# Attention and routed experts: value projection spread between the first maxima chunks, a second query layout, reciprocals on GpSimd

**Profile.** How to read it: one execution, slowest core, us unless ns; L and a number is a source line. 1 busy time by engine, 2 the same in 40 slices (tenths; PEclk the granted TensorE clock), 3 DMA queues, 4 the chain that set the end, 5 groups by cost and what they waited for, 6 DMA issues and landing times.

```text
span 2987.9 us, 98091 instructions
## 1 busy us (share of the span) xinstructions
PE 2891.8 (97%) x26610; PEld 1162.4 (39%) x26610; DVE 2553.6 (85%) x2663; ACT 2377.5 (80%) x4498; POOL 628.7 (21%) x1576
## 2 busy tenths in 40 slices
PE   6989999999999999999999999999999999999998
PEld 3413333333333333333333333333333333278887
DVE  5689999999999999999999999999999999421111
ACT  5259999999999999999899999999999999912222
POOL 0012222222222222222111111111111111124443
PEclk9879999999999999999999999999999999999999
DMA  6313333333333333333333333333333323265554
GB/s 196 84 34 58 59 63 63 63 63 63 63 63 63 63 63 63 63 63 60 58 62 63 63 63 63 63 63 63 63 63 63 62 60 64 66 230 211 200 204 146
DMA packets 311452, 246.63 MB, mean 83 GB/s; under 512 B 249841, under 2 KB 286967, under 8 KB 293239
## 3 DMA queue, kind: packets, MB, share of 16 engines
q1 hardware_dynamic: 303770, 229.91, 34.4%
q0 software_dynamic: 7648, 16.29, 1.7%
HBM read 186.77 MB, written 27.04 MB: 72 GB/s over the span
## 4 chain that ended last, share of the span: by engine, by line
PE 46%; DVE 30%; issue 12%; POOL 5%; SPq 4%; POOLq 1%; DMA 1%; DVEq 0%; ACT 0%; ACTq 0%
DVE chunk_max L814 28%; PE pv L530 15%; PE st L503 14%; PE ring L613 5%; PE st L624 5%; PE ring L512 2%; PE ring L473 2%; SPq L353 2%; POOL v_unit L947 2%; PE ring L589 1%; PE st L446 1%; DMA o_in<-pv_sb 1%; POOLq L63 1%; SPq L377 1%; SPq L337 1%
## 5 line engine op out<-in xcount | busy, mean ns | idle before, releaser
L693 ACT ACTIVATE big<-st 128x512 f32<-128x512 f32 x4096 | 2191.7, 599 | 273.8 <-PE st L503 187.0
L814 DVE TENSOR_REDUCE chunk_max<-ring 128x1 f32<-128x1024 f32 x2048 | 2362.0, 1213 | 19.6 <-PE ring L512 8.0
L512 PE MATMUL ring<-keys,queries 48*128 48x512 f16 x4096 | 1306.2, 394 | 17.5 <-DVE chunk_max L814 15.4
L530 PE MATMUL pv<-big,v_unit 128*32 128x256 f32 x16384 | 1287.6, 392 | 30.0 <-POOL v_unit L947 28.7
L503 PE MATMUL st<-queries,keys 51*128 51x512 f16 x4096 | 1265.5, 382 | 5.1 <-ACT big L693 0.5
L503 PEld LDWEIGHTS st<-queries,keys 51*128 51x128 f16 x4096 | 312.5, 93 | 913.7 <-issue 864.1
L530 PEld LDWEIGHTS pv<-big,v_unit 128*32 128x32 f32 x16384 | 340.0, 108 | 684.3 <-issue 675.0
L512 PEld LDWEIGHTS ring<-keys,queries 48*128 48x128 f16 x4096 | 389.8, 111 | 102.8 <-issue 59.0
L974 POOL TENSOR_TENSOR o_pairs<-o_in 128x256 f32<-128x256 f32 x128 | 93.6, 731 | 1317.5 <-DMA o_in<-pv_sb 1317.5
L713 ACT ACTIVATE big<-ring,b_sb 128x256 f32<-128x256 f32 x184 | 77.1, 471 | 241.2 <-PE ring L613 241.2
L613 PE MATMUL ring<-v_unit,v_all 128*128 128x256 f32 x736 | 162.8, 379 | 0.5 <-DVE x_sb L908 0.5
(11 more groups left out here) (97 smaller groups left out, 789.9 us busy)
## 6 DMA issues: line engine op xcount, KB each, us to landing
keys<-k_parts SPq DMA_DIRECT2D x256, 256.0 KB
v_all<-w SPq DMA_DIRECT2D x46, 1024.0 KB, 6.1
keys<-k_parts SPq DMA_DIRECT2D x256, 128.0 KB
o_in<-pv_sb SPq DMA_DIRECT2D x1024, 32.0 KB, 2.1
queries<-q_parts SPq DMA_DIRECT2D x256, 32.0 KB
queries<-max_parts SPq DMA_DIRECT2D x384, 1.0 KB
x_sb<-x SPq DMA_DIRECT2D x4, 1024.0 KB, 9.5
xn_rows<-wide SPq DMA_DIRECT2D x4, 1024.0 KB, 4.6
```

The costliest lines, as they stand in the source:

```text
L512: ins = nc.tensor.matmul(ring[:, c % 2, half, :], queries[0:SPLIT_ROWS, t, qt:QB:QT], keys[0:SPLIT_ROWS, t, kc * KCHUNK + half * 512:kc * ...
L530: last = nc.tensor.matmul(pv[c:c + VCOL, lo:hi], v_unit[:, t, j, :], probs[:, j % PBUFS, lo:hi], start=(j < 4 and lo == 0), stop=(j >= KT ...
L693: nc.scalar.activation(probs[:, j % PBUFS, :], st[:, j % STBUFS, :], ACT.Exp, scale=0.25).then_inc(st_taken, 1)
L814: nc.vector.tensor_reduce(chunk_max[:, t, c // NKC, c % NKC:c % NKC + 1], ring[:, c % 2, :, :].rearrange("p a b -> p (a b)"), axis=X_AXIS, ...
```

**Starting point.**

| | before |
|---|---|
| time, median of 3 runs | 2993.77 us (2991.33 to 2995.56) |
| profiled execution: its own time, span | 2989.75 us, 2987.9 us |
| mean granted TensorE clock | 0.986 |
| TensorE (PE) busy | 2891.8 us, 97% |
| VectorE (DVE) busy | 2553.6 us, 85% |
| ScalarE (ACT) busy | 2377.5 us, 80% |
| GpSimd (POOL) busy | 628.7 us, 21% |
| chain that ended last | PE 46%, DVE 30%, issue 12%, POOL 5%, SP queue 4% |
| maxima chunk on VectorE (L814) | 2048, 1213 ns each |
| maxima matmul (L512), and its weight load | 4096, 394 ns; 111 ns |
| score matmul for the exponential (L503), and its weight load | 4096, 382 ns; 93 ns |
| reciprocal on VectorE, 128x64 (L821) | 128, 548 ns |
| small GpSimd operation 128x4 (L956), 128x64 (L980) | 193 ns, 321 ns |
| window 0 to 115 us: granted clock | 1.00 |
| window 115 to 130 us, 130 to 170 us: granted clock | 0.90, 0.50 |
| window 200 to 1000 us: PE, DVE, ACT busy of 800 us | 785.50, 792.70, 731.84 us |

**Reference program.**

```python
def attn(x, Wqkv, bqkv, Wout, bout):          # H = 16, HD = 16
    qkv = (x @ Wqkv + bqkv).reshape(b, s, H, 3 * HD)
    q, k, v = (qkv[..., :HD], qkv[..., HD:2 * HD], qkv[..., 2 * HD:])
    scores = jnp.einsum('bqhd,bkhd->bhqk', q, k) / jnp.sqrt(jnp.float32(HD))
    attn = jax.nn.softmax(scores, axis=-1)
    out = jnp.einsum('bhqk,bkhd->bqhd', attn, v).reshape(b, s, e)
    return out @ Wout + bout

def ffn(x, wr, br, w1, b1, w2, b2):
    expert_id = jnp.argmax(jnp.einsum('bsh,he->bse', x, wr) + br, axis=-1)
    h = gelu(jnp.einsum('bsh,ehf->ebsf', x, w1) + b1[:, None, None, :])
    y = jnp.einsum('ebsf,efh->ebsh', h, w2) + b2[:, None, None, :]
    return jnp.einsum('ebsh,bse->bsh', y, jax.nn.one_hot(expert_id, E))

xn = layernorm(x)
out = x + attn(xn, ...) + ffn(xn, ...)
```

**Patch.** The queries are stored a second time in another order (`q_tiles`): GpSimd reorders each item of 512 so that the queries of one maxima chunk lie side by side, and SyncE stores it with two more transfers per item (twelve stores a round instead of eight); the maxima matmul reads its weights contiguously. The unit's shift parts, in their old order, still fit the queries of the exponential scores. Of the 32 value tiles, six come before the first maxima chunk and 26 one by one behind the chunks of the first two units. ScalarE instead of VectorE copies them, the values' bias is added on GpSimd when a unit's values are laid out, and the router's bias when the experts are chosen, now after the second unit's maxima. The reciprocal of the row sums leaves VectorE: GpSimd makes a first guess by integer arithmetic and refines it in three steps of three operations. `pv_sb` has two buffers, and SyncE issues the transfers of the sums ahead of those of the shift parts and stores the scaled rows one step later.

```diff
--- before.py
+++ after.py
@@ -37,8 +37,11 @@
 NBATCH = KT // BATCH
 PV_AT = 1
 LATE = 2
+V_FIRST = 6
 LAST_COLS = (0, 344, 688, 2 * QB)
 PBUFS = 16
+INV_MAGIC = float(0x7ef31200)
+INV_STEPS = 3
 STBUFS = 3
 VCOL = 2 * D
 GROUPS = P // VCOL
@@ -88,6 +91,7 @@
 
         q_parts = nc.dram_tensor("q_parts", (H, PARTS, D, S), F16).ap()
         k_parts = nc.dram_tensor("k_parts", (H, PARTS, D, S), F16).ap()
+        q_tiles = nc.dram_tensor("q_tiles", (H, PARTS, D, S), F16).ap()
         o_rows = nc.dram_tensor("o_rows", (H, D, S), F32).ap()
 
 
@@ -154,6 +158,7 @@
         o_pairs = sb("o_pairs", [P, 2, 2, QW])
         o_sum = sb("o_sum", [P, 2, QW])
         inv_sum = sb("inv_sum", [P, QW])
+        inv_rest = sb("inv_rest", [P, QW])
         o_out = sb("o_out", [P, QW])
         wqk_sb = sb("wqk_sb", [P, KH, 2 * E])
         wvr_sb = sb("wvr_sb", [P, KH, E + N_EXPERTS])
@@ -181,8 +186,9 @@
         w_flat = wide[:, :, :].rearrange("p t e -> p (t e)")
         qk_f32 = w_flat[:, 0:4 * 512].rearrange("p (m s) -> p m s", m=4)
         qk_stage = w_flat[:, 4 * 512:8 * 512].bitcast(F16).rearrange("p (m a s) -> p m a s", m=4, a=PARTS)
+        q_turn = w_flat[:, 8 * 512:10 * 512].bitcast(F16).rearrange("p (m a s) -> p m a s", m=2, a=PARTS)
         wqk_abs = v_flat[:, 0:KH * 2 * E].rearrange("p (k n) -> p k n", k=KH)
-        pv_sb = sb("pv_sb", [P, QB])
+        pv_sb = sb("pv_sb", [P, 2, QB])
         scores = sb("scores", [P, KT, N_EXPERTS])
         oT = wide[:, :, :].rearrange("p t e -> p (t e)").rearrange("p (k s) -> p k s", k=KH)
 
@@ -210,6 +216,8 @@
         qk_copied = sem("qk_copied")
         part2_ready = sem("part2_ready")
         stored = [sem(f"stored{n}") for n in range(4)]
+        q_turned = sem("q_turned")
+        turn_stored = [sem(f"turn_stored{n}") for n in range(2)]
         sp_turns = sem("sp_turns")
         pool_turns = sem("pool_turns")
         abs_ready = sem("abs_ready")
@@ -318,11 +326,21 @@
                     sp.dma_start(dst[h0:h0 + 8, part, :, bass.ds(nc_ * 512, 512)],
                                  qk_stage[:, mt, part, :]).then_inc(stored[mt], 16)
 
+            def store_tiles(nc_, mt):
+                wait_alone(sp, q_turned, 2 * nc_ + mt + 1, sp_turns)
+                for part in range(PARTS):
+                    sp.dma_start(q_tiles[8 * mt:8 * mt + 8, part, :, bass.ds(nc_ * 512, 512)],
+                                 q_turn[:, mt, part, :]).then_inc(turn_stored[mt], 16)
+
             with sp.Fori(0, S // 512) as nc_:
                 for mt in range(4):
                     store_parts(nc_, mt)
+                for mt in range(2):
+                    store_tiles(nc_, mt)
             for n in range(4):
                 wait(sp, stored[n], S // 512 * PARTS * DMA)
+            for n in range(2):
+                wait(sp, turn_stored[n], S // 512 * PARTS * DMA)
 
             def load_unit(u, t, row, signal):
 
@@ -331,7 +349,7 @@
                 else:
                     head, block_no = (u >> 3) & 15, u & 7
                 k_src = k_parts[bass.ds(head, 1), :, :, :].rearrange("h a d s -> (h a d) s")
-                q_src = q_parts[bass.ds(head, 1), :, :, bass.ds(block_no * QB, QB)]
+                q_src = (q_parts if row else q_tiles)[bass.ds(head, 1), :, :, bass.ds(block_no * QB, QB)]
                 sp.dma_start(keys[row:row + 2 * D, t, :], k_src[0:2 * D, :]).then_inc(signal, 16)
                 sp.dma_start(keys[row + 2 * D:row + 3 * D, t, :], k_src[0:D, :]).then_inc(signal, 16)
                 sp.dma_start(queries[row:row + 2 * D, t, :],
@@ -343,14 +361,14 @@
                 load_unit(u, u, 0, a_loaded[u])
                 load_unit(u, u, LOW, b_loaded[u])
 
-            def load_sums(s):
+            def load_sums(s, t):
 
                 wait_alone(sp, pairs_summed, s - 1, sp_turns)
                 wait_alone(sp, pv_copied, s, sp_turns)
                 for g in range(GROUPS):
                     for part in range(2):
                         row = g * VCOL + part * D
-                        sp.dma_start(o_in[:, part, g, :], pv_sb[row:row + D, :]).then_inc(sums_loaded, 16)
+                        sp.dma_start(o_in[:, part, g, :], pv_sb[row:row + D, t, :]).then_inc(sums_loaded, 16)
 
             def store_rows(s):
 
@@ -372,13 +390,14 @@
                     if not first:
                         wait_alone(sp, st_full, item_base(s), sp_turns)
                         load_unit(s + 1, 1 - t, LOW, b_loaded[1 - t])
+                    if sums:
+                        load_sums(s, 1 - t)
                     wait_alone(sp, parts_ready, s + 2, sp_turns)
                     for n in range(SHIFTS):
                         sp.dma_start(queries[SHIFT_AT + n:SHIFT_AT + n + 1, 1 - t, :],
                                      max_parts[:, n * QT:(n + 1) * QT]).then_inc(b_loaded[1 - t], 16)
-                    if sums:
-                        load_sums(s)
-                        store_rows(s)
+                    if sums and not (isinstance(s, int) and s == 1):
+                        store_rows(s - 1)
 
             step(-1, 1, first=True, sums=False)
             step(0, 0, first=True, sums=False)
@@ -395,7 +414,8 @@
             step(62, 0)
             step(62, 1, ahead=False)
             step(63, 0, ahead=False)
-            load_sums(UNITS - 1)
+            store_rows(UNITS - 2)
+            load_sums(UNITS - 1, 0)
             store_rows(UNITS - 1)
 
             def load_rows(b):
@@ -415,7 +435,7 @@
             load_expert(0, 0)
             for b in range(NQB - 1):
                 load_rows(b)
-            load_sums(UNITS)
+            load_sums(UNITS, 1)
             load_expert(1, 1)
             store_rows(UNITS)
             load_rows(NQB - 1)
@@ -481,7 +501,7 @@
                 for mt in range(4):
                     qk_item(c, mt)
 
-            for kt in range(TILES):
+            for kt in range(V_FIRST):
                 value_tile(kt)
             pe.wait_ge(qk_copied, 32)
             pe.wait_ge(ones_ready, 1)
@@ -509,7 +529,7 @@
                 if half == 0:
                     pe_wait(ring_free, CHUNKS * (s + 2) + c - 1)
                 qt, kc = c // NKC, c % NKC
-                ins = nc.tensor.matmul(ring[:, c % 2, half, :], queries[0:SPLIT_ROWS, t, qt:QB:QT],
+                ins = nc.tensor.matmul(ring[:, c % 2, half, :], queries[0:SPLIT_ROWS, t, qt * P:(qt + 1) * P],
                                        keys[0:SPLIT_ROWS, t, kc * KCHUNK + half * 512:kc * KCHUNK + (half + 1) * 512],
                                        start=True, stop=True)
                 if half:
@@ -541,6 +561,12 @@
                         if lo <= at:
                             pv_ready(s, b)
                         pv_cols(t, b, max(lo - at, 0), min(hi - at, QB))
+
+            def rank_tokens():
+                pe.wait_ge(one_hot_ready, 1)
+                oh = one_hot[:, :, :].rearrange("p t e -> p (t e)")
+                nc.tensor.matmul(pv[:, 0:KT * N_EXPERTS], before[:, :], oh, start=True, stop=True)
+                nc.tensor.matmul(pv[:, KT * N_EXPERTS:], ones[:, :], oh, start=True, stop=True).then_inc(ranks_ready, 1)
 
             def step(i, t, maxima=True, exp=True, prev=True):
 
@@ -554,6 +580,10 @@
                         exp_scores(s, t, j)
                     if maxima:
                         max_scores(s, t, j)
+                    if not exp and j % 2 and V_FIRST + CHUNKS * t + j // 2 < TILES:
+                        value_tile(V_FIRST + CHUNKS * t + j // 2)
+                    if isinstance(s, int) and s == 0 and j == 1:
+                        rank_tokens()
 
                     if j % 2 == PV_AT:
                         b, half = j // BATCH - LATE, j // 2 % 2
@@ -566,12 +596,8 @@
 
             step(-1, 0, exp=False, prev=False)
 
-            pe.wait_ge(one_hot_ready, 1)
-            oh = one_hot[:, :, :].rearrange("p t e -> p (t e)")
-            nc.tensor.matmul(pv[:, 0:KT * N_EXPERTS], before[:, :], oh, start=True, stop=True)
-            nc.tensor.matmul(pv[:, KT * N_EXPERTS:], ones[:, :], oh, start=True, stop=True).then_inc(ranks_ready, 1)
+            step(-1, 1, exp=False, prev=False)
             pe.wait_ge(v_copied, TILES)
-            step(-1, 1, exp=False, prev=False)
             step(0, 0, prev=False)
             step(0, 1)
             with pe.Fori(1, 63) as i:
@@ -668,6 +694,8 @@
                 nc.scalar.activation(qk_f32[:, mt, :], bank(mt), ACT.Identity, bias=qk_bias[:, mt:mt + 1],
                                      scale=qk_scale[:, mt:mt + 1]).then_inc(qk_f32_ready, 1)
                 wait(act, stored[mt], DMA * PARTS * c)
+                if mt < 2:
+                    wait(act, q_turned, 2 * c + mt - 1)
                 nc.scalar.activation(qk_stage[:, mt, 0, :], bank(mt), ACT.Identity, bias=qk_bias[:, mt:mt + 1],
                                      scale=qk_scale[:, mt:mt + 1]).then_inc(qk_copied, 1)
 
@@ -679,11 +707,17 @@
                 for mt in range(4):
```

(104 more changed lines are left out.)

**Effect.** The edit cost 1.3% of the run time.

| | before | after |
|---|---|---|
| time, median | 2992.69 us (2991.33 to 2995.56, 4 runs) | 3029.59 us (3027.38 to 3032.31, 4 runs) |
| ratio after / before | | 1.0127 [1.0114, 1.0139] |
| profiled span | 2987.9 us | 3026.8 us |
| mean granted TensorE clock | 0.986 | 0.974 |
| VectorE busy | 2553.6 us | 2509.0 us |

What follows compares the result with a forecast made beforehand. The prediction took VectorE and TensorE at nearly the same pace to bound the attention, and serial chains the two ends. Attention -44, start +8 and end +4 summed to -32 us, 2962 us, range 2930 to 3004.

Steps and rivals of the forecast that it cites:

- The value tiles between the chunks "give back some 24 us": Start: putting 26 value tiles between maxima chunks, where TensorE was taken to idle half the time, gives back some 24 us.
- The prediction's way to slower: Start: TensorE, starved and waiting, falls to half clock, 2.6 us a chunk, ending near 3025 us; slower had chance 0.20.
- The four extra stores a round, 19 us: Query and key projection: twelve stores need over 9 us, making each of eight rounds some 2.4 us longer, 19 us.
- the wait, 10 us: Start: only six tiles hide storing and loading of queries and keys, so TensorE waits some 10 us for the first unit.
- The attention, 0.35 us a unit or 44 us: Attention: removing VectorE's reciprocal and giving the maxima contiguous weights wins 0.35 us for each of 126 units, 44 us.
- the 0.56 us between this unit and one without maxima: Attention: the most a unit can win, from 19.03 us with maxima against 18.47 us in the last unit without.
- The end, 4 us for the last inversion on GpSimd: End of the kernel: loses 4 us more because the last inversion on GpSimd is in the chain.
- GpSimd's ten more operations, some 5 us that make the shift parts 1 to 3 us late: Attention: ten more small operations per unit, some 5 us, make the next shift parts 1 to 3 us late, with room.

**Why the prediction was wrong.**

The prediction was 2962 us, a gain of 32 us, with slower at a chance of 0.20 and a range up to 3004 us; the kernel went from 2992.69 to 3029.59 us.

**The main cause.** Only six value tiles are left to bridge the time in which the first unit's queries and keys are stored and loaded. TensorE idles for 13.16 us and enters the maxima chunks with its granted clock at 0.50, and the 26 value tiles that were moved between the chunks run at 0.50 too: 3.02 us for a chunk with a tile. With 20 tiles ahead, the wait was 1.45 us, and the same mix ran at 1.00 and took 1.62 us. That is 26 x 1.40 = 36 us. With the wait of 13.16 us, and less the 12 us that spreading gives at 1.00 (below), it makes some 37 us. Measured up to the first copy of the sums, the end of the start, spreading the tiles costs 39.7 us against the same kernel with all 32 ahead; some 4 us of this are a later begin of that one execution, whose clock was at 0.50 from 32 to 40 us. The other large part of the lost start is the second query layout, 23.4 us with all tiles ahead; the rest of the change gives 4.1 us back, and the three make the 59.0 us by which the start grew. The main cause was shown by one constant: with 20 instead of 6 value tiles ahead of the chunks, and all else of the change kept, the kernel took 2987.16 us, and with all 32 ahead 2992.22 us. Taking out the second query layout and its stores but leaving six tiles ahead gave 3021.27 us, with a wait of 8.13 us, the same clock of 0.50 and 3.03 us a chunk; the same kernel with 14 tiles ahead waited 0.85 us, ran the chunks at 1.00 and took 2978.21 us.

The Trainium skill (TensorE: Matmul & The Clock Gate, "HAM oscillation — how this bites in real kernels") says that a wait for a transfer between groups of matmuls lets the clock drop, so that the next group starts slow. The trace agrees: in the kernel with six tiles ahead and no second layout TensorE was idle for 8.13 us up to 106.96 us, and its clock was 0.69 from 100 to 104 us and 0.50 from 104 to 108 us. The same page of the Trainium skill ("What's actually happening") has activity release the lower clock. Here the measurement narrows that: in the same kernel TensorE's records are without a gap from 107 to 184 us, and the clock stayed at 0.50.

**The value tiles between the chunks "give back some 24 us": the step that failed.** It took the price of a tile at the upper clock, 0.9 us, and let it vanish into idle time, because the maxima chunks "leave TensorE idle half the time". They did not: the profile before has TensorE busy for 35.41 of the 40 us from 130 to 170 us, the very stretch into which the tiles went, with the clock at 0.50, and at 1.00 in the stretch from which they came. At 0.50 a chunk needs 1.03 us of maxima matmuls, and only VectorE's pace of 1.18 us hid that. A tile put in the gap of 0.15 us adds 3.02 - 1.18 = 1.84 us, twice its price at 1.00. Measured, the spreading cost 33.4 us of the start without the second layout and 39.7 us with it. Even at 1.00 it gives less than was reckoned: a chunk grows from 1.18 to 1.62 us with a tile that takes 0.9 us alone, a gain of 0.46 us a tile, 12 us for 26.

**The danger was seen and priced too low.** The prediction's way to slower named this wait and the half clock, with 2.6 us a chunk and 3025 us; 3.02 us and 3029.59 us were measured. That the two totals lie so close is in part luck: the 3025 us went with a gain of 0.1 us a unit where 0.18 us was measured, and with some 40 us lost in the start (3025 - 2994, plus 126 x 0.1, less 4 at the end) where it was 59.0 us. The rows for giving it more than a chance of 0.20 were there in the trace before. SyncE issued the loads for the first two units from 101.46 us up to this one, where six tiles would end near 100:

```profile
109.86 0.41 SPq L339 DMA_DIRECT2D queries<-q_parts  x1
```

And the clock was at 0.50 behind 128 us, after a single gap of 3.03 us and with gaps of 0.2 us from then on.

**The four extra stores a round, 19 us, and the wait, 10 us: right in kind, a little small.** A round went from 6.93 to 10.10 us, not 9.3. The first chunk starts when the reloaded data are there, and SyncE's first load was issued at 131.15 us instead of 101.46. With the value tiles first, which hides most of the wait, the second layout costs 23.4 us of the start; the wait was 13.16 us. The prediction did not name two smaller waits of the change: 4.90 us for ScalarE's copy of the third value tile, and 2.72 us for the choice of experts, which now stands behind the second unit's maxima and had cost TensorE no wait before.

**The attention, 0.35 us a unit or 44 us: mis-sized, and put down to the wrong part.** A unit went from 19.02 to 18.84 us, 23.3 us in all. The prediction saw VectorE's reciprocal of 0.46 us in the unit and took most of the 0.56 us between this unit and one without maxima for winnable; but in a unit with maxima TensorE itself was busy for 982.64 of 1000 us before, and 982.03 after. With the reciprocal put back on VectorE a unit took 18.89 us, so its removal gives 0.05 us; with the strided weights put back a unit took 18.98 us, so the contiguous weights give 0.13 to 0.15 us; a weight load took 93 instead of 111 ns. VectorE and TensorE were near balance: VectorE fell out of the chain (30% to 2%), and TensorE, whose work had hardly shrunk, filled it (46% to 92%). That VectorE catches up in the three chunks at a unit's begin, where TensorE has the last part of the products with the values as well, would explain why a delay of 0.46 us cost 0.05; that is argued, not shown.

**The end, 4 us for the last inversion on GpSimd: right.** With the reciprocal on VectorE the part behind the last copy of the sums took 376.3 us, with it on GpSimd 379.4 us. So the move gives about 6 us in the units and costs 3 us at the end, and the kernel with it undone took 3028.04 us, the same.

**GpSimd's ten more operations, some 5 us that make the shift parts 1 to 3 us late: the price right, the lateness none.** In one unit they run from 1514.59 to 1519.34 us, 4.75 us, and behind them GpSimd still waited 0.90 us for the maxima from which it makes the shift parts; in the 128 units together it waited 151.8 us for them. With the reordering of the queries and the bias of the values it went from 628.7 to 1099.5 us busy.

The parts add up: start 59.0, attention -23.3, end 3.2, together 38.9 us, the difference of the two spans.

**What to carry to other kernels.**

Before work is moved into an engine's idle time, read the clock of the stretch that receives it: gaps that a slow partner sets can hide a half clock, and the moved work then costs twice its price, on the path. Work that stands between a store and its reload is also a bridge: leave as much of it as the latency needs and spread only the rest (14 tiles left, or 20 with the extra stores, were enough here; no numbers between were tried). Where two engines run at nearly the same pace, a saving on one is worth only the little until the other binds.

**What the hardware showed that I had not expected.**

- The clock depended on how a stretch was entered. The same mix of f16 maxima matmuls and f32 value tiles, with gapless records on TensorE, ran at 1.00 from 108 to 136 us when it followed dense value tiles, and at 0.50 from 108 to 184 us when it followed 8.13 us of idle time. What in the mix keeps the lower level from being left stays open; no run tried it.
- Dense value tiles alone did bring the clock back: with 20 of them first it was 0.57 from 116 to 120 us, behind a wait of 4.06 us, and 1.00 in the windows from 120 to 136 us.
- At the upper clock a chunk and its tile took 1.62 us with contiguous weights and 1.64 us with strided ones, at the lower 3.02 and 3.03 us.
